# Reordering the beginning and the end of a graph network kernel with a gated update

### What is the reference?

```python
xc = transpose(x, (0, 2, 1))
h = relu(bn1(conv1d(xc, conv1_w, pad=0)))              # 1 tap
h = bn2(conv1d(h, conv2_w, pad=8))                     # 17 taps
x_conv = transpose(relu(h + xc), (0, 2, 1))
s = x @ w_se.T + b_se                                  # 3 numbers per node
sq = sum(s * s, -1)
dist = sq[:, :, None] + sq[:, None, :] - 2.0 * einsum('bnd,bmd->bnm', s, s)
A = exp(-dist) * adj
msg = relu(x @ w_msg.T + b_msg)
x_nmp = einsum('bnm,bmd->bnd', A, msg)
gi = concatenate([x_conv, x_nmp], -1) @ w_ih.T + b_ih
gh = x @ w_hh.T + b_hh
r = sigmoid(gi_r + gh_r); z = sigmoid(gi_z + gh_z)
n = tanh(gi_n + r * gh_n)
out = layernorm(x + (1.0 - z) * n + z * x)
```

### What was edited?

At the start the normalisation constants wait for the one vector load alone and are computed ahead of the node messages; the two bias loads get a semaphore of their own. ScalarE copies both score operands out of PSUM (before, it copied one and VectorE the other), and VectorE rounds the positive corner taps in its place. In batch 0 the x remainder for batch 1 is subtracted by VectorE instead of GpSimd, and the last weight remainder comes one step earlier. At the end the last exponential goes ahead of c_f, the statistics of batch 6 are taken one step earlier, the x parts of two gates stand ahead of the last sum of messages, and the transposition of the first half stands ahead of the last three products.

```diff
--- before.py
+++ after.py
@@ -161,6 +161,11 @@
             slots = w[:, W_C2:W_16].rearrange("p (k m) -> p k m", k=9)
             return slots[:, k0:k1:step]
 
+        def x_low(eng, n, p):
+
+            eng.wait_ge(x_hi_set, n + 1)
+            eng.tensor_tensor(x_lo[p][:], x_f[p][:], x_hi[p][:].bitcast(F32), ALU.subtract).then_inc(x_lo_set, 1)
+
         def by_four(t):
 
             return t.rearrange("p (r u) -> p r u", r=4)
@@ -245,7 +250,7 @@
             return rest.rearrange("p (c n) -> p c n", n=P + SOFF)[:, :, a:z]
 
 
-        w_first_in = sem("w_first_in"); w_node_in = sem("w_node_in"); w_conv_in = sem("w_conv_in"); w_16_in = sem("w_16_in"); w_gates_in = sem("w_gates_in"); v_in = sem("v_in"); x_in = sem("x_in"); xg_in = sem("xg_in")
+        w_first_in = sem("w_first_in"); w_node_in = sem("w_node_in"); w_conv_in = sem("w_conv_in"); w_16_in = sem("w_16_in"); w_gates_in = sem("w_gates_in"); v_in = sem("v_in"); b_in = sem("b_in"); x_in = sem("x_in"); xg_in = sem("xg_in")
         adj_in = [sem(f"adj_in{q}") for q in range(SLOTS)]
         y_out_free = sem("y_out_free")
         ident_zero = sem("ident_zero"); ident_set = sem("ident_set")
@@ -311,8 +316,8 @@
             sp.dma_start(w_node[:, P:P + 3], w_se).then_inc(w_node_in, 16)
             sp.dma_start(raw_c1, w_c1).then_inc(w_first_in, 16)
             sp.dma_start(vecs[:], vec).then_inc(v_in, 16)
-            sp.dma_start(bmsg[:], b_msg.partition_broadcast(P)).then_inc(v_in, 16)
-            sp.dma_start(bse[:, 0:3], b_se.partition_broadcast(P)).then_inc(v_in, 16)
+            sp.dma_start(bmsg[:], b_msg.partition_broadcast(P)).then_inc(b_in, 16)
+            sp.dma_start(bse[:, 0:3], b_se.partition_broadcast(P)).then_inc(b_in, 16)
             sp.dma_start(gates[:, N:N + 4 * STEPS4 * P], w_c2[:, 0:4 * STEPS4 * P]).then_inc(w_conv_in, 16)
             sp.dma_start(raw_16, w_c2[:, 4 * STEPS4 * P:TAPS * P]).then_inc(w_16_in, 16)
             load_adj(0, 0)
@@ -641,11 +646,11 @@
                     mm = pe.transpose(y_last(c), g_n[:, c * P:(c + 1) * P], ident[:])
                 mm.then_inc(yT_ready, 1)
 
-            sum_messages(g, p, NC - 1, False)
+            pe.wait_ge(y_outer_set, B)
+            half_of(ps_c, W_HH + P, x_h, x_l, 0, True, False)
             pe.wait_ge(exp_done, B * NC)
             half_of(ps_s, W_HH, x_h, x_l, 0, True, False)
-            pe.wait_ge(y_outer_set, B)
-            half_of(ps_c, W_HH + P, x_h, x_l, 0, True, False)
+            sum_messages(g, p, NC - 1, False)
             pe.wait_ge(c_lo_set, B)
             half_of(ps_s, W_IHC, c_h, c_l, 0, False, False)
             half_of(ps_c, W_IHC + P, c_h, c_l, 0, False, False)
@@ -660,11 +665,10 @@
                 if h == 1:
                     half_of(ps_c, W_HH + P, x_h, x_l, 1, True, False)
                     half_of(ps_c, W_IHC + P, c_h, c_l, 1, False, False)
+                    for k in range(2):
+                        pe.wait_ge(normed[k], B)
+                    turned(0)
                 half_of(ps_c, W_IHN + P, n_h, n_l, h, False, True).then_inc(z_ready, 1)
-            for h in range(2):
-                pe.wait_ge(normed[h], B)
-            pe.wait_ge(r_act, B + 1)
-            turned(0)
             pe.wait_ge(z_act, B)
             for _ in range(KEEP_WARM):
                 pe.matmul(ps_c[:, 0:BANK // 2], w_hi[:, W_C1:W_C1 + P], x_hi[p][:, 0:BANK // 2], start=True, stop=True)
@@ -807,10 +811,9 @@
 
             def batch(b, p, first, last):
                 for c in range(NC):
+                    exps(b, c, first)
                     if c == NC - 1 and last:
                         c_full(b, True)
-                    exps(b, c, first)
-                    if c == NC - 1 and last:
                         c_high(b, True)
                     if c == SPLIT[0] and not first:
                         a_high(b, c)
@@ -873,14 +876,10 @@
             x_high(0, 0, False)
             act.wait_ge(dv_set, 1)
             h_full(0, False, ps_c)
+            act.wait_ge(score_zero, 2)
+            both_operands(0)
+            ee_high(0, False)
             act.wait_ge(w_conv_in, 16)
-            act.copy(w_slots(w_hi, C00, C22 + 1, 3), taps[:, 0:4:3]).then_inc(w_pos_hi_set, 1)
-            act.wait_ge(score_zero, 2)
-            act.wait_ge(aug_ready, 1)
-            for h in range(2):
-                act.copy(score_l[0:KROWS, h * N // 2:(h + 1) * N // 2],
-                         ps_s[2 * h * QUAD:2 * h * QUAD + KROWS, 0:N // 2]).then_inc(operands_set, 1)
-            ee_high(0, False)
             act.activation(w_slots(w_hi, C02, C20 + 1), taps[:, 1:3], ACT.Identity,
                            scale=-1.0).then_inc(w_neg_hi_set, 1)
             act.wait_ge(w_16_in, 16)
@@ -1181,6 +1180,7 @@
                     sums_of_taps()
                     sum_of_four_taps()
                 if c == 2:
+                    x_low(dve, b + 1, 1 - p)
                     inner_differences(dve, b)
                     w_sum_low(0)
                     h3_low(dve, b)
@@ -1190,10 +1190,10 @@
                 if c == 4:
                     outer_differences_low(dve, b)
                     w_sum_low(2)
+                    w_sum_low(3)
                 if c == 5:
                     messages_and_s(b + 1, True, False)
                     score_rows(b + 1)
-                    w_sum_low(3)
                 if c == SPLIT[1]:
                     msg_low(b + 1, 1 - p)
                 if c == 7:
@@ -1210,6 +1210,8 @@
                 if c == 7:
                     y_outer(b, p)
                 mask(b, c)
+                if c == 6:
+                    norm_measure(b - 1, (0, NC))
                 if c in SPLIT:
                     a_low(b, c)
                 if c == 0:
@@ -1225,9 +1227,8 @@
                     y_corners(b, p, 1, False)
                     blend_n(b - 1)
                 if c == 7:
+                    norm_variance(b - 1, (0, NC))
                     c_low(b)
-                    norm_measure(b - 1, (0, NC))
-                    norm_variance(b - 1, (0, NC))
 
             def batch(b, p, first, last):
                 for c in range(NC):
@@ -1296,9 +1297,8 @@
             dve.wait_ge(x_hi_set, 1)
             dve.tensor_tensor(x_lo[0][:], x_f[0][:], x_hi[0][:].bitcast(F32), ALU.subtract).then_inc(x_lo_set, 1)
 
-            dve.wait_ge(v_in, 16 * 3)
+            dve.wait_ge(v_in, 16)
             dve.tensor_scalar(bn_var[:], vecs[:, V1:V2 + 1:V2 - V1], EPS, None, ALU.add).then_inc(bn_eps, 1)
-            messages_and_s(0, False, False, s_only=True)
             dve.wait_ge(bn_rstd, 1)
             for k, (g, b, m, sc, sh) in enumerate(((G1, B1, M1, SC1, SH1), (G2, B2, M2, SC2, SH2))):
                 dve.tensor_tensor(dv[:, sc:sc + 1], vecs[:, g:g + 1], bn_var[:, k:k + 1],
@@ -1315,17 +1315,17 @@
             dve.tensor_scalar(dv[:, HB_R:HB_Z + 1], dv[:, HB_R:HB_Z + 1], 0.5, None, ALU.mult)
             dve.tensor_scalar(dv[:, HB_N:HB_N + 1], vecs[:, BH_N:BH_N + 1], 0.5, None,
                               ALU.mult).then_inc(dv_set, 1)
+            dve.wait_ge(b_in, 16 * 2)
+            messages_and_s(0, False, False, s_only=True)
             score_rows(0)
+            dve.wait_ge(w_conv_in, 16)
+            dve.tensor_copy(w_slots(w_hi, C00, C22 + 1, 3), taps[:, 0:4:3]).then_inc(w_pos_hi_set, 1)
             dve.wait_ge(h_f_set, 1)
             dve.wait_ge(pads_set, 1)
             outer_differences(dve, 0)
             both_differences(dve, 0)
-            dve.wait_ge(aug_ready, 1)
-            for h in range(2):
-                dve.tensor_copy(score_r[0:KROWS, h * N // 2:(h + 1) * N // 2],
-                                ps_s[(2 * h + 1) * QUAD:(2 * h + 1) * QUAD + KROWS, 0:N // 2]).then_inc(operands_set, 1)
+            rest_of_messages()
             both_differences_low(dve, 0)
-            rest_of_messages()
             corners_low()
             runs(dve, batch)
             for h in range(2):
@@ -1386,11 +1386,6 @@
                 pool.wait_ge(rstd_set, n + 1)
                 pool.tensor_tensor(shift[:, of], norm_m[:, of], rstd[:, of], ALU.mult).then_inc(shift_set, 1)
 
-            def x_low(n, p):
-                pool.wait_ge(x_hi_set, n + 1)
-                pool.tensor_tensor(x_lo[p][:], x_f[p][:], x_hi[p][:].bitcast(F32),
-                                   ALU.subtract).then_inc(x_lo_set, 1)
-
             def blend(g):
                 pool.wait_ge(q_set, g + 1)
                 pool.tensor_tensor(g_n, g_n, g_z, ALU.subtract).then_inc(y_set, 1)
@@ -1400,8 +1395,8 @@
                     inner_differences(pool, b)
                     inner_differences_low(pool, b)
                     h3_low(pool, b)
-                if not last:
-                    x_low(b + 1, 1 - p)
+                if not first and not last:
+                    x_low(pool, b + 1, 1 - p)
                 if not first:
                     outer_differences_low(pool, b)
                 if not last:
```

### What did one profiled run look like?

The page is one execution under the profiler, slowest core; times in us unless marked ns, Lnnn a source line. Parts: engine busy times, 40 slices in busy tenths (PEclk is TensorE's granted clock), DMA queues, the critical chain, the costliest instruction groups (busy, mean ns, idle before and its releaser), DMA issues.

```text
span 419.4 us, 6236 instructions
## 1 busy us (share of the span) xinstructions
PE 402.8 (96%) x2146; PEld 318.3 (76%) x2146; DVE 299.1 (71%) x518; ACT 221.6 (53%) x275; POOL 153.7 (37%) x110
## 2 busy tenths in 40 slices
PE   8889999999999999999999999999999999999791
PEld 8858677887787787778877877887777787778480
DVE  5999863879556985579738894569846797374775
ACT  2863665446744584437753477345835376532352
POOL 1024401476044631476024751446214760230102
PEclk9999999999999999999999999999999999999897
DMA  7644152223612344222722145123541226120011
GB/s 235 249 135 157 61 202 101 67 84 116 237 50 100 102 152 151 97 77 78 252 93 100 50 138 212 50 100 100 195 139 66 100 91 206 57 102 0 0 52 50
DMA packets 21825, 48.26 MB, mean 115 GB/s; under 512 B 2353, under 2 KB 11441, under 8 KB 21681
## 3 DMA queue, kind: packets, MB, share of 16 engines
q1 hardware_dynamic: 21808, 48.06, 33.4%
HBM read 43.85 MB, written 4.19 MB: 115 GB/s over the span
## 4 chain that ended last, share of the span: by engine, by line
PE 87%; DVE 9%; issue 2%; ACT 1%; POOL 0%; ACTq 0%; POOLq 0%; DVEq 0%
PE ps_c L433 25%; PE ps_m L377 23%; PE ps_n L407 18%; PE ps_s L389 6%; PE ps_n L403 5%; PE ps_m L501 2%; DVE a_f L914 2%; PE ps_m L547 1%; PE ps_n L605 1%; PE ps_c L377 1%; PE ps_s L377 1%; PE ps_s L508 1%; PE ps_s L501 1%; PE ps_n L377 1%; ACT a_f L680 0%
## 5 line engine op out<-in xcount | busy, mean ns | idle before, releaser
L914 DVE TENSOR_TENSOR a_f<-a_f,adj_ring 128x1024 f32<-128x1024 f32 x64 | 97.8, 1528 | 84.0 <-ACT a_f L680 84.0
L680 ACT ACTIVATE a_f<-ps_s 128x1024 f32<-128x1024 f32 x64 | 65.7, 1027 | 97.7 <-PE ps_s L389 97.2
L407 PE MATMUL ps_n<-a_f,msg 128*128 128x512 f32 x200 | 95.8, 602 | 3.9 <-DVE a_f L914 3.9
L433 PE MATMUL ps_c<-d_hi,w_hi 128*128 128x256 f32 x320 | 89.2, 287 | 0.6 <-DVE w_lo L1153 0.6
L433 PE MATMUL ps_c<-d_lo,w_hi 128*128 128x256 f32 x320 | 88.2, 283 | 0.0
L433 PE MATMUL ps_c<-d_hi,w_lo 128*128 128x256 f32 x320 | 88.0, 283 | 0.0
L433 PEld LDWEIGHTS ps_c<-d_hi,w_hi 128*128 128x128 f32 x320 | 59.3, 189 | 6.3 <-issue 1.6
L433 PEld LDWEIGHTS ps_c<-d_lo,w_hi 128*128 128x128 f32 x320 | 59.3, 188 | 2.2
L433 PEld LDWEIGHTS ps_c<-d_hi,w_lo 128*128 128x128 f32 x320 | 59.5, 189 | 1.1
L407 PEld LDWEIGHTS ps_n<-a_f,msg 128*128 128x128 f32 x200 | 35.7, 192 | 30.3 <-issue 24.5
L389 PE MATMUL ps_s<-score_r,score_l 128*128 128x512 f32 x128 | 56.7, 524 | 0.9 <-DVE score_r L1325 0.9
(11 more groups left out here) (232 smaller groups left out, 769.8 us busy)
## 6 DMA issues: line engine op xcount, KB each, us to landing
adj_ring<-adjT_in SPq DMA_DIRECT2D x64, 512.0 KB, 3.3
x_f<-xT_in SPq DMA_DIRECT2D x8, 512.0 KB, 3.7
x_gate<-xT_in SPq DMA_DIRECT2D x8, 512.0 KB, 4.5
out<-gates SPq DMA_DIRECT2D x32, 128.0 KB, 1.9
gates<-w_c_in SPq DMA_DIRECT2D x1, 1024.0 KB, 5.8
msg<-w_hh_in SPq DMA_DIRECT2D x1, 192.0 KB, 6.4
msg<-w_ih_in SPq DMA_DIRECT2D x1, 192.0 KB, 6.4
x_gate<-w_ih_in SPq DMA_DIRECT2D x1, 192.0 KB, 6.7
```

The source lines that it names most:

```text
L407: mm = pe.matmul(o, msg[p][:, c * P:(c + 1) * P], r, start=(c == 0), stop=(c == NC - 1))
L433: return pe.matmul(ps_c[:, at:at + T], w_at(w_lo if s == 2 else w_hi, k, t), (d_lo if s == 1 else d_hi)[:, d, t:t + T], start=begins, stop ...
L680: act.activation(a_f[c % ABUF][:], ps_s[:], ACT.Exp, scale=-1.0).then_inc(exp_done, 1)
L914: dve.tensor_tensor(a_f[c % ABUF][:], a_f[c % ABUF][:], adj_ring[:, c % SLOTS, :], ALU.mult).then_inc(masked, 1)
```

### How long did it take before?

| | before |
|---|---|
| time, median of 3 runs | 418.71 us (418.61 to 418.97) |
| profiled execution, own time | 421.15 us |
| its span | 419.4 us |
| TensorE (PE) busy | 402.8 us, 96% |
| VectorE (DVE) busy | 299.1 us, 71% |
| ScalarE (ACT) busy | 221.6 us, 53% |
| GpSimd (POOL) busy | 153.7 us, 37% |
| PE busy, granted PE clock, 388 to 393 us | 2.65 of 5.00 us, 1.00 |
| PE busy, granted PE clock, 393 to 397 us | 4.00 of 4.00 us, 0.57 |
| PE busy, granted PE clock, 397 to 408 us | 11.00 of 11.00 us, 1.00 |
| DVE busy, 16 to 48 us | 31.5 of 32.0 us |

### What was expected?

TensorE was taken as the bound, with savings only at start, batch 0 and end: 0.8 + 2.0 + 4.5 = 7.3 us off, 411.4 us. Predicted 411.5 us, range 410.0 to 414.0.

### Did it help?

New time over old: 0.9891, so faster.

The changed kernel takes 414.69 us (median; 414.07 to 415.38), the kernel before 418.84 us (418.61 to 420.73) beside it; the ratio is 0.9891, 95% interval 0.9859 to 0.9924. The prediction was 411.5 us, 410.0 to 414.0. The direction was right; the time lies above the range, and the gain of 4.15 us is little more than half of the 7.3 us forecast.

A forecast was written before the change was run, and what follows sets the result against it.

The forecast's parts named there:

- The clock did stay up behind the new last sum: End: TensorE's clock, 0.57 of full behind its wait, should stay up, the last sum taking about 1.8 us instead of 2.8.
- the term of the end: Behind the last batch: earlier last exponential, x parts filling TensorE's 2.35 us wait, clock kept up, earlier transposition; 4.5 us off.
- the page shows TensorE as the bound: Body: TensorE busy for 96% of the span, so savings only where it stands still: start, batch 0, end.
- The start, 0.8 us: Start: score copies on ScalarE and earlier constants move scores over 1 us; rounding of d_f stays near 15.7 us; 0.8 us off.
- Batch 0, 2.0 us: Batch 0: waits for the mask and last weight remainder go, together 2.2 us, VectorE perhaps keeping some; 2.0 us in the sum.
- the 1.6 us behind the slow sum of taps: Batch 0: sum of taps takes 2.75 us beside GpSimd, delaying the next mask; TensorE's 1.6 us wait should go.
- the 0.6 us for the last weight remainder: Batch 0: TensorE's wait of 0.6 us should go because that remainder is done earlier.
- Half a microsecond had been allowed for VectorE: Batch 0: VectorE, full there, may keep half a microsecond of the 2.2 us gain.
- The x remainder on VectorE: Batch 0: with the remainder on VectorE, about 1.2 us later in its queue, TensorE's 1.6 us mask wait goes.
- last exponential first: End: the last exponential waits 1.15 us behind c_f; moved ahead, the last mask comes 1.2 us sooner.
- the earlier transposition: End: transposing earlier adds 0.6 us to the gain.
- The way to a slower kernel that the prediction named: VectorE passes 1.2 us to TensorE, earlier statistics delay last a_lo and mask as much, end wins nothing: 420.3 us; slower 0.02.

### Why the prediction missed: the price of a clock fall that the base's median did not hold, and a full VectorE

The main cause: the prediction put together its gain from the trace of one execution and took it off the median of others. That trace, with a span of 419.4 us in an execution of 421.15 us, showed TensorE's clock at 0.50, its lower level of 1.2 GHz, behind its last wait, and the prediction counted the end of that fall as won. In a second trace of the same kernel, with a span of 417.2 us, the same wait of 2.34 us was followed by a clock of 1.00. From the start of the last sum of messages to the first product of the remaining gates (the first n product) the first took 6.32 us, the second 4.61 us: 1.71 us that the median of 418.71 us did not hold and the change could not win from it. All three executions behind that median (418.61 to 418.97 us) lie among those that later showed a high mean clock (418.25 to 419.49 us) and below those with a low one (420.02 to 421.31 us). The clock did stay up behind the new last sum, as forecast. The step that failed is the term of the end that counted this as a gain over the median: 4.5 us were forecast for the end, and with the end alone the kernel won 2.7 us over executions without the fall. The other large shortfall lay in the beginning: 2.8 us were forecast for start and batch 0 together, and with the beginning alone the kernel won 1.3 us.

The lines on which the points about the beginning rest, first from the second trace of the kernel before, then from the changed kernel, then from the changed kernel with the remainders of the gate weights three steps earlier:

```profile
7.83 0.71 PE L615 MATMUL ps_c<-x_hi,w_hi 128*128 128x512 f32 x2
...
19.99 1.88 PE L407 MATMUL ps_n<-a_f,msg 128*128 128x512 f32 x4
...
45.37 1.88 PE L407 MATMUL ps_n<-a_f,msg 128*128 128x512 f32 x4
...
48.89 0.66 PE L508 MATMUL ps_s<-ident,s_aug 128*128 128x128 f32 x4
```

```profile
8.67 0.71 PE L620 MATMUL ps_c<-x_hi,w_hi 128*128 128x512 f32 x2
...
20.10 1.88 PE L412 MATMUL ps_n<-a_f,msg 128*128 128x512 f32 x4
...
42.80 1.88 PE L412 MATMUL ps_n<-a_f,msg 128*128 128x512 f32 x4
...
47.46 0.66 PE L513 MATMUL ps_s<-ident,s_aug 128*128 128x128 f32 x4 [1.26 <-ACT a_f L684]
```

```profile
7.06 0.71 PE L620 MATMUL ps_c<-x_hi,w_hi 128*128 128x512 f32 x2
...
19.33 1.88 PE L412 MATMUL ps_n<-a_f,msg 128*128 128x512 f32 x4
```

Point by point:

- That the page shows TensorE as the bound, and that only the start, batch 0 and the end can give anything: right. Between the transposition for batch 1 and the last batch the changed kernel is ahead of the second trace by 1.43 us all the way (48.89 against 47.46 us, and 388.12 against 386.69 us).
- The start, 0.8 us from the score copies of ScalarE and the earlier constants: in these traces won only where TensorE's opening was late. From the first product of the 1-tap convolution to the first sum of messages the kernel before took 12.15 us in its first trace (8.53 to 20.68 us) and 12.16 us in its second. The changed kernel took 11.43 us, 0.7 us less. In three further traces with the changed start, where that product came at 7.06 to 7.41 us, the same stretch took 12.17 to 12.28 us, and nothing was won: there ScalarE stood idle for 1.40 us ahead of its score copies, waiting for the transposed scores. How soon that product comes follows from TensorE's 22 opening transpositions, which no edit touches and which took 3.92 to 4.96 us from trace to trace. That is also why the changed kernel's first sum comes no sooner than in the second trace (20.10 against 19.99 us): its opening was later by more than the change won.
- Batch 0, 2.0 us: 1.5 us came. From the first sum of messages to the transposition for batch 1 the second trace took 28.90 us, the changed kernel 27.36 us. Both waits went as forecast, the 1.6 us behind the slow sum of taps and the 0.6 us for the last weight remainder, and 2.6 us were won on the second trace by the sum of step 5 (45.37 against 42.80 us). Then 1.3 us were given back in a wait that was not foreseen: transposition for batch 1, behind the last exponential, behind the message rounding, behind the remainders of the gate weights in VectorE's queue. Half a microsecond had been allowed for VectorE. With these remainders three steps earlier the wait was gone and the span fell from 412.7 to 411.7 us.
- The x remainder on VectorE: right in kind, but worth 0.9 us and not the 1.6 us of the wait that it removed. With it back on GpSimd the wait for the third mask was 1.1 us and the span at the high clock 413.6 us instead of 412.7. The sum of taps took 2.75 us beside GpSimd and 0.69 us without it. The Trainium skill (SBUF — State Buffer, terms, "shared port pair") says that VectorE and GpSimd arbitrate for a pair of ports which one of them holds for a whole instruction. By that rule what is slow is the instruction of VectorE that needs those ports while GpSimd holds them, and not this sum in particular. The trace agrees: with the remainder back on GpSimd it was the mask, begun 0.25 us after GpSimd's subtraction, that took 3.42 us instead of 1.22.
- The end, 4.5 us: right over an execution with the fall, too much by the price of the fall over one without. With the end alone the median span was 414.3 us; executions of before had 418.8 us at the low mean clock and 417.0 us at the high one, so it won 4.5 or 2.7 us. The sizes of its parts, changed kernel against second trace: last exponential first 1.10 us (1.2 forecast), last sum to first n product 1.23 us without the clock, and the rest of the end, with the earlier transposition, 0.64 us (0.6 forecast). The forecast's own parts, 4.1 us up to the first n product and 0.6 us behind it, make 4.7 and not 4.5 us.
- Why the fall comes in some executions only: of 29 executions of before, 15 had a mean clock of 0.990 or less, with spans 1.8 us longer than those of the other 14. Both traces of executions at such a low mean clock show the fall behind the last wait, and none of the six at a higher one does; that every low mean clock comes from this fall is not shown. The Trainium skill (TensorE: Matmul & The Clock Gate, "What's actually happening") says that the hardware looks at the engine's activity in a window that runs free and does not begin anew with a kernel. That agrees with a fall that the same wait brings in one execution and not in the next; no run here set the phase, so it is not shown. With idle products filling most of the wait the median did not move (ratio 0.9992, 0.9974 to 1.0011), and low mean clocks still came in half of the executions, at a smaller price of 0.9 us; where, stays open.
- The way to a slower kernel that the prediction named, VectorE passing its added work on with nothing won at the end: the first half came in part, the second did not.

Taken together, by the spans of executions at the high clock: 1.3 us from the beginning and 2.7 us from the end, measured one by one, are 4.0 us; both together gave 4.3 us (417.0 against 412.7 us), and 4.15 us by the medians. Against the executions of the kernel before that have the fall, with a span of 418.8 us, the same change is worth 6.1 us, so what it wins depends on which executions it is compared with.

### What carries over to other kernels?

Before a sum is taken from a trace, its own execution's time is to be compared with the median: here 421.15 beside 418.71 us said that the trace held 2.4 us which the median did not, and a clock of 0.50 in one stretch was the first place to look. Traces also begin unlike each other: here the first product of the 1-tap convolution came at 7.06 to 8.67 us, so a stage is to be compared by its length and not by when it ends. A removed wait is worth only what the next engine in line can follow: with VectorE busy for 31.5 of 32 us in batch 0, the 2.6 us won on the way shrank to 1.4 at the next point where its queue was due. In such a queue the order counts as much as the amount; moving 1.5 us of work three steps ahead won 1.0 us.

### What did the runs show of the hardware that was not expected?

A wait of 2.35 us was followed by half the clock, from 393.0 to about 396.5 us, in one execution, and the same wait of 2.34 us by a full clock in another of the same program; with the beginning alone changed, a wait of 2.34 us was followed by half the clock too. The same 22 opening transpositions took 4.96 us in the changed kernel's trace and 3.92 us with the remainders of the gate weights moved, a move far behind them:

```profile
1.58 4.96 PE L610 MATMUL ps_n<-ident 128*128 128x128 f32 x22 [1.58 <-POOL ident L1376]
```

```profile
1.58 3.92 PE L610 MATMUL ps_n<-ident 128*128 128x128 f32 x22 [1.58 <-POOL ident L1375]
```

And an instruction of VectorE can be much longer than its size beside GpSimd: in the changed kernel the square of 128 x 32 elements took 1.74 us while GpSimd took differences, and 0.19 us at the start without it:

```profile
9.64 0.19 DVE L972 TENSOR_TENSOR s_sq<-s_f 128x32 f32<-128x32 f32 x1
...
39.50 1.74 DVE L972 TENSOR_TENSOR s_sq<-s_f 128x32 f32<-128x32 f32 x1
```
